# A transformer stack of six layers on one core: the loop over the batches written out

## The chip, the core and the metric

The kernel runs on one NeuronCore of a Trainium2 chip. The time is that of the device, in microseconds (us), from one launch that works through all 32 batches. Before the change the median of 3 runs is 6441.98 us (6437.12 to 6442.73). Lower is better.

## The reference

The input is x of 32 batches, each of 256 tokens by 256 features, in float32, with a context ctx of the same shape. Six residual layers follow each other, each with a layer norm behind it; a batch never reads another batch's data:

```python
x = _layernorm(x + _L0_attn_ref(x, ...))             # causal attention, 16 heads of 32
x = _layernorm(x + _L0_xattn_ref(x, ctx, ctx, ...))  # stabilized mLSTM, 8 heads
x = _layernorm(x + _L0_ffn_ref(x, ...))              # 16 columns of 64 neurons, the best one is kept
x = _layernorm(x + _L1_attn_ref(x, ...))             # Mamba: 512 channels, 16 states, a scan over time
x = _layernorm(x + _L1_xattn_ref(ctx, ctx, x, mask, ...))  # cross attention, 16 heads of 16
x = _layernorm(x + _L1_ffn_ref(x, ...))              # half of the tokens picked, attention among them
```

## The kernel before

The work on one batch is cut into steps with names such as attn0_q, mamba_u12 or moe_out, and the steps into three stages: FIRST (layers 1 to 3), SECOND (Mamba's projections and its first 12 of 16 units) and THIRD (the other units, the last two layers). One **body** does the stages of three batches at once: the first of batch b, the second of b - 1, the third of b - 2. `ORDER` is a list, written out by hand, of all steps of a body; every engine walks through the same list and issues its own part of each step. TensorE does the matrix products and transposes, ScalarE exponentials and copies out of PSUM, VectorE scans, sums and products, GpSimd a handful of additions a body (lines 1555 to 1578), SyncE's queue all transfers.

Each engine has a function `run(steps, before, k)`, which issues one body. It is called 34 times: three times with part of the steps while the pipeline fills (bodies 0 to 2), then for bodies 3 to 31 with all of `ORDER`, and twice while it drains. k is 0 or 1 in turn, the **phase**: two sets of semaphores, one counting in this body while the other is cleared. The step `turn` in the middle of the order does that: each engine empties its pipe and signals, SyncE then clears the other set and opens its gate. At the head of each body an engine waits for the gate and drains (lines 440, 866, 1189, 1549).

Bodies 3 to 30 stand in a hardware loop, on each of the five engines' instruction streams: `Fori(3, NB - 1, 2)` with NB = 32 makes 14 passes, each with two bodies (k = 1, then k = 0), lines 848, 1167, 1533, 1638 and 1753. At the end of a pass each engine adds to its counter, compares, and jumps back to the loop's start or, after the fourteenth pass, goes on. Body 31 and the two draining bodies are written out behind it. Every engine jumps on its own; there is no barrier.

In SyncE's loop the counter b is in a register, and three transfers of a body take their address from it: the context of the first stage (line 1679), that of the third (line 1723), and the store of the result (line 1726); a fourth loads the next x (line 1694, in the step ffn0_m0). The transfers of the weights that are loaded anew in each body (lines 1684 and 1687, 1 MB each) don't depend on b. The context of line 1679 is used at the step mlstm_c.

At the end of a body the last steps are those of two layer norms: VectorE line 1199 (statistics), ScalarE lines 871 and 872, VectorE line 1207, then SyncE's store. The next body begins with attn0_x on TensorE (transposes, line 446) and ScalarE (the copy of them, line 882), the projections q and k (line 455), and Mamba's units on VectorE (lines 1387, 1394, 1400) and ScalarE (line 1065).

Of the kernel before, what the change touches and what calls it, by code (L numbers as in the profile page):

```python
# [4 lines left out]
NB, T, D, P = 32, 256, 256, 128  # L5
# [147 lines left out]
def part(*stages):  # L153

    return [s for s in ORDER if s == "turn" or any(s in st for st in stages)]


def build(nc, a, out):
# [3 lines left out]
    with ctx:  # L162
# [195 lines left out]
        class Ring:  # L358
# [22 lines left out]
            def open(self, pe, name):  # L381
                i, _, before, _ = self.at[name]
                if before:
                    pe.wait_ge(self.phase.free[before[0]], before[1])
                elif self.past and self.past.last[i]:
                    before = self.past.last[i]
                    pe.wait_ge(self.past.phase.free[before[0]], before[1])
                return banks[i]
# [4 lines left out]
            def made(self, eng, name):  # L393

                i, n, _, _ = self.at[name]
                eng.wait_ge(self.phase.full[i], n)
                return banks[i]
# [31 lines left out]
        with nc.Block() as block:  # L429

            @block.tensor
            def _(pe):
# [412 lines left out]
                run(part(FIRST), [], 0)  # L845
                run(part(FIRST, SECOND), part(FIRST), 1)
                run(ORDER, part(FIRST, SECOND), 0)
                with pe.Fori(3, NB - 1, 2):
                    run(ORDER, ORDER, 1)
                    run(ORDER, ORDER, 0)  # L850
                run(ORDER, ORDER, 1)
# [5 lines left out]
            def _(act):  # L857
# [306 lines left out]
                run(part(FIRST), [], 0)  # L1164
                run(part(FIRST, SECOND), part(FIRST), 1)
                run(ORDER, part(FIRST, SECOND), 0)
                with act.Fori(3, NB - 1, 2):
                    run(ORDER, ORDER, 1)
                    run(ORDER, ORDER, 0)
                run(ORDER, ORDER, 1)  # L1170
# [5 lines left out]
            def _(dve):  # L1176
# [353 lines left out]
                run(part(FIRST), [], 0)  # L1530
                run(part(FIRST, SECOND), part(FIRST), 1)
                run(ORDER, part(FIRST, SECOND), 0)
                with dve.Fori(3, NB - 1, 2):
                    run(ORDER, ORDER, 1)
                    run(ORDER, ORDER, 0)
                run(ORDER, ORDER, 1)
# [5 lines left out]
            def _(pool):  # L1542
# [92 lines left out]
                run(part(FIRST), [], 0)  # L1635
                run(part(FIRST, SECOND), part(FIRST), 1)
                run(ORDER, part(FIRST, SECOND), 0)
                with pool.Fori(3, NB - 1, 2):
                    run(ORDER, ORDER, 1)
                    run(ORDER, ORDER, 0)  # L1640
                run(ORDER, ORDER, 1)
# [5 lines left out]
            def _(sp):  # L1647
# [102 lines left out]
                run(part(FIRST), [], 0, 0, None)  # L1750
                run(part(FIRST, SECOND), part(FIRST), 1, 1, None)
                run(ORDER, part(FIRST, SECOND), 0, 2, 0)
                with sp.Fori(3, NB - 1, 2) as b:
                    run(ORDER, ORDER, 1, b, b - 2)
                    run(ORDER, ORDER, 0, b + 1, b - 1)
                run(ORDER, ORDER, 1, NB - 1, NB - 3)
# [67 lines left out]
```

## Time and profile before

| what | value |
|---|---|
| median of 3 runs | 6441.98 us |
| the profiled execution, its own time | 6440.35 us |
| its span, first to last instruction | 6438.3 us |
| TensorE busy with products | 5224.7 us, 81% |
| VectorE busy | 4739.5 us, 74% |
| ScalarE busy | 3852.6 us, 60% |
| GpSimd busy | 274.1 us, 4% |
| 16 DMA engines, data queue | 17.9% |
| instructions in the record, all engines | 107161, of them 80260 TensorE's |
| granted TensorE clock, mean | 0.865 |

Each figure but the first two is of one execution taken by the profiler. Busy leaves out what an engine's sequencer does alone: register arithmetic, branches, waits on semaphores, issuing transfers. PEld is TensorE's weight load, which overlaps its products (PE). "issue" as a releaser of idle time means that the engine waited for nothing that the profile shows. A small q behind an engine marks its sequencer. Queues of the kind "instruction" carry the program's own code from memory to the engines. No engine is busy all the time, and the page's chain of waits reaches back over the last microseconds alone, so the length of a body has to be read from instructions that come once a body.

### The profile page before, as it was taken

What the parts mean: (1) busy time and instruction counts of PE and PEld (TensorE: products, weight loads), DVE (VectorE), ACT (ScalarE), POOL (GpSimd) and SP (SyncE); (2) the same over time, 40 slices, a digit from 0 to 9 for tenths busy, and PEclk for the clock granted to TensorE, in tenths of its full rate; (3) what the DMA queues carried; (4) which work ended last, traced back from release to release, by engine and by line L of the source; (5) the groups of instructions that cost most, each with busy time, mean ns of one, the idle gap of its engine ahead of it and who ended that gap; (6) DMA issues with size and microseconds to landing.
All of it is one profiled execution on the core that took longest, in us unless ns stands there. A gap on an engine that the chain in (4) does not pass through costs nothing. (4 is left out here: it accounts for less than half of the span.)

```text
span 6438.3 us, 107161 instructions
## 1 busy us (share of the span) xinstructions
PE 5224.7 (81%) x40130; PEld 3626.6 (56%) x40130; DVE 4739.5 (74%) x7338; ACT 3852.6 (60%) x9223; POOL 274.1 (4%) x239
## 2 busy tenths in 40 slices
PE   5788878888887888878888788888878888788865
PEld 3456655556555555555556555565555566555543
DVE  2577777777687787777777787777777877777874
ACT  3466656666555666656666556665556666556653
POOL 0000000000000000000000000000000000000000
PEclk8789888889888898888889888898888898888977
DMA  1221112221112221112211112211112212112210
GB/s 65 56 57 40 53 39 55 55 59 40 54 34 60 55 58 41 53 34 55 60 46 49 52 39 55 60 41 52 47 47 55 59 40 53 40 54 55 58 45 6
DMA packets 150544, 318.40 MB, mean 49 GB/s; under 512 B 31008, under 2 KB 98744, under 8 KB 141648
## 3 DMA queue, kind: packets, MB, share of 16 engines
q1 hardware_dynamic: 149968, 310.84, 17.9%
q8 instruction: 347, 5.69, 0.4%
q14 instruction: 229, 1.88, 0.1%
HBM read 267.69 MB, written 42.99 MB: 48 GB/s over the span
## 5 line engine op out<-in xcount | busy, mean ns | idle before, releaser
L1394 DVE TENSOR_TENSOR_SCAN second<-second 128x1024 f32<-128x1024 f32 x512 | 1158.6, 2278 | 147.5 <-ACT second L1065 144.1
L1065 ACT ACTIVATE second<-second,anew 128x255 f32<-128x255 f32 x2048 | 852.2, 504 | 10.5 <-DVE second L1394 7.7
L1387 DVE TENSOR_TENSOR second<-second 128x1024 f32<-128x1024 f32 x512 | 614.1, 1215 | 142.5 <-PE ybank L691 96.7
L1400 DVE TENSOR_TENSOR second<-second 128x1024 f32<-128x1024 f32 x512 | 614.3, 1216 | 1.3
L1098 ACT ACTIVATE third<-bank,xnm 128x256 f32<-128x256 f32 x1024 | 397.6, 478 | 279.2 <-DVE xnm L1442 272.2
L691 PE MATMUL ybank<-second,sumi 128*32 128x256 f32 x4096 | 347.3, 425 | 140.1 <-DVE second L1400 109.3
L1228 DVE TENSOR_REDUCE nmx<-bank 128x2 f32<-128x512 f32 x256 | 175.9, 687 | 296.2 <-PE bank L499 246.6
L1442 DVE TENSOR_REDUCE xnm<-bank 128x4 f32<-128x1024 f32 x256 | 309.5, 1219 | 57.9 <-PE bank L726 52.4
L927 ACT ACTIVATE first<-bank,nmx 128x256 f32<-128x256 f32 x512 | 247.3, 483 | 164.6 <-DVE nmx L1229 163.3
L455 PE MATMUL bank<-xT,wq 128*128 128x256 f32 x512 | 201.7, 578 | 142.3 <-ACT xT L882 142.3
L736 PE MATMUL bank<-ident,third 128*128 128x128 f32 x2048 | 278.7, 283 | 18.2 <-ACT first L935 8.0
L726 PE MATMUL bank<-third 32*128 32x256 f32 x2048 | 292.8, 403 | 0.0
L736 PEld LDWEIGHTS bank<-ident,third 128*128 128x128 f32 x2048 | 225.8, 143 | 90.0 <-issue 72.3
L691 PEld LDWEIGHTS ybank<-second,sumi 128*32 128x32 f32 x4096 | 97.2, 113 | 290.9 <-DVE second L1400 190.9
L1140 ACT ACTIVATE third<-bank,xnm 128x128 f32<-128x128 f32 x512 | 145.5, 369 | 192.2 <-DVE xnm L1496 192.2
L455 PEld LDWEIGHTS bank<-xT,wq 128*128 128x128 f32 x512 | 153.7, 308 | 187.3 <-ACT xT L882 152.2
L1109 ACT ACTIVATE third<-bank 128x1024 f32<-128x1024 f32 x256 | 249.3, 1010 | 5.3 <-PE bank L736 5.3
L726 PEld LDWEIGHTS bank<-third 32*128 32x128 f32 x2048 | 176.3, 185 | 123.0 <-issue 110.2
L455 PE MATMUL bank<-second,win 128*128 128x256 f32 x1024 | 240.5, 388 | 1.8 <-ACT second L882 1.8
L499 PE MATMUL bank<-first 32*128 32x256 f32 (+1 forms) x2048 | 238.5, 350 | 0.0
L882 ACT ACTIVATE third<-bank 128x256 f32<-128x256 f32 (+1 forms) x192 | 86.1, 449 | 254.3 <-PE bank L769 159.4
L1555 POOL TENSOR_TENSOR x<-x,pbr 128x512 f32<-128x512 f32 x32 | 97.8, 3057 | 3290.3 <-DVE x L1207 3290.3
(289 smaller groups left out, 11923.6 us busy)
## 6 DMA issues: line engine op xcount, KB each, us to landing
second<-dt_rows SPq DMA_DIRECT2D x512, 128.0 KB, 3.0
second<-dx_rows SPq DMA_DIRECT2D x512, 128.0 KB, 3.5
first<-in_wproj SPq DMA_DIRECT2D x32, 1024.0 KB, 6.2
first<-in_wcols SPq DMA_DIRECT2D x32, 1024.0 KB, 5.3
second<-bc_rows SPq DMA_DIRECT2D x256, 128.0 KB, 3.0
dt_rows<-second SPq DMA_DIRECT2D x128, 128.0 KB, 2.4
dx_rows<-second SPq DMA_DIRECT2D x128, 128.0 KB, 2.4
x<-in_x SPq DMA_DIRECT2D x33, 256.0 KB, 2.8
```

The costliest lines, as they stand in the source:

```text
L455: last = mm(bk[:, m * n:(m + 1) * n], w[:, k, (m0 + m) * P:(m0 + m + 1) * P], src[:, k, 0:n], start=(k == 0), stop=(k == kt - 1))
L691: last = mm(ybank[32 * g:32 * g + 32, 0:T], sumi[:, :], hs[k % 2][:, g, :], start=(ng == 0), stop=(ng == NP - 1))
L726: last = mm(bk[:, m * T:(m + 1) * T], xqm[o:o + 32, m, j, qt * P:(qt + 1) * P], xkT[o:o + 32, j, :], start=False, stop=(m == 1), skip_grou ...
L736: last = pe.transpose(bk[:, m * P:(m + 1) * P], xpr[:, u % 2, m * T + k * P:m * T + (k + 1) * P], ident[:, :])
L927: A(d[:, (h + 1) * T:(h + 2) * T], bk[:, 0:T], ACT.Exp, bias=nmx[:, p % 2, h:h + 1])
L1065: last = A(dA[k % 2][:, g, 1:T], dtR[ct % 2][:, g, 1:T], ACT.Exp, scale=anew[:, 4 * ct + g, ng:ng + 1])
L1098: last = A(xpr[:, u % 2, (m0 + m) * T:(m0 + m + 1) * T], bk[:, m * T:(m + 1) * T], ACT.Exp, bias=xnm[:, u % 2, m0 + m:m0 + m + 1])
L1109: A(xpT[:, g % 2, :, :, qt * P:(qt + 1) * P], pair.rearrange("p k (m q) -> p k m q", m=4), ACT.Copy).then_inc(ring.free(f"xTA{u}"), 1)
L1387: TTn(hs[k % 2], dxR[ct % 2], brep[:, ng, :].unsqueeze(1).to_broadcast([P, 4, T]), ALU.mult).then_inc(sig("dBx_ready"), 1)
L1394: dve.tensor_tensor_scan(flat, dA[k % 2].rearrange("p g t -> p (g t)"), flat, 0.0, ALU.mult, ALU.add).then_inc(sig("scanned"), 1)
L1400: TTn(hs[k % 2], hs[k % 2], crep[:, u % NP, :].unsqueeze(1).to_broadcast([P, 4, T]), ALU.mult).then_inc(sig("hc_ready"), 1)
L1442: dve.tensor_reduce(xnm[:, u % 2, :], pair.rearrange("p b (m k) -> p (b m) k", m=2), AX.X, ALU.max, negate=True).then_inc(sig("score_max"), 1)
```

## The change

On all five engines the hardware loop becomes a Python loop, so that `run` is called for each body and the program holds 34 bodies in a row. The instructions of a body and their order stay. In SyncE's stream b is then a number, and the addresses of the transfers are constants. The counter, the comparison and the jump go.

```diff
@@ -845,7 +845,7 @@
                 run(ORDER, part(FIRST, SECOND), 0)
-                with pe.Fori(3, NB - 1, 2):
+                for _ in range(3, NB - 1, 2):
                     run(ORDER, ORDER, 1)
                     run(ORDER, ORDER, 0)
                 run(ORDER, ORDER, 1)
@@ -1164,7 +1164,7 @@
-                with act.Fori(3, NB - 1, 2):
+                for _ in range(3, NB - 1, 2):
@@ -1530,7 +1530,7 @@
-                with dve.Fori(3, NB - 1, 2):
+                for _ in range(3, NB - 1, 2):
@@ -1635,7 +1635,7 @@
-                with pool.Fori(3, NB - 1, 2):
+                for _ in range(3, NB - 1, 2):
@@ -1750,7 +1750,7 @@
                 run(ORDER, part(FIRST, SECOND), 0, 2, 0)
-                with sp.Fori(3, NB - 1, 2) as b:
+                for b in range(3, NB - 1, 2):
                     run(ORDER, ORDER, 1, b, b - 2)
                     run(ORDER, ORDER, 0, b + 1, b - 1)
                 run(ORDER, ORDER, 1, NB - 1, NB - 3)
```

## Rows read from the trace of the kernel before

**Rows 1.** GpSimd in order of time: start, us, engine, line, operation; line 1555.

```profile
673.00 3.18 POOL L1555 TENSOR_TENSOR x<-x,pbr 128x512 f32<-128x512 f32 x1 [100.94 <-DVE x L1207]
...
864.11 3.17 POOL L1555 TENSOR_TENSOR x<-x,pbr 128x512 f32<-128x512 f32 x1 [101.03 <-DVE x L1207]
...
1062.09 3.18 POOL L1555 TENSOR_TENSOR x<-x,pbr 128x512 f32<-128x512 f32 x1 [101.32 <-DVE x L1207]
...
1253.26 3.18 POOL L1555 TENSOR_TENSOR x<-x,pbr 128x512 f32<-128x512 f32 x1 [101.08 <-DVE x L1207]
...
5731.40 3.17 POOL L1555 TENSOR_TENSOR x<-x,pbr 128x512 f32<-128x512 f32 x1 [103.31 <-DVE x L1207]
...
5922.65 3.17 POOL L1555 TENSOR_TENSOR x<-x,pbr 128x512 f32<-128x512 f32 x1 [101.05 <-DVE x L1207]
...
6113.80 3.17 POOL L1555 TENSOR_TENSOR x<-x,pbr 128x512 f32<-128x512 f32 x1 [101.03 <-DVE x L1207]
```

**Rows 2.** All engines in order of time, from body 4 to body 5, over the loop's jump.

```profile
915.63 0.72 PEld L446 LDWEIGHTS bank<-ident,x 128*128 128x128 f32 x4 [3.27 <-issue]
...
915.79 0.20 ACT L872 ACTIVATE rsB<-lnB 128x2 f32<-128x2 f32 x1
...
916.80 0.41 SPq L1726 DMA_DIRECT2D out<-yB  x1
917.92 0.39 SPq L1679 DMA_DIRECT2D first<-in_ctx  x1
...
919.68 2.36 DVE L1387 TENSOR_TENSOR second<-second 128x1024 f32<-128x1024 f32 x2 [2.91 <-issue]
922.40 0.60 ACT L882 ACTIVATE xT<-bank 128x512 f32<-128x512 f32 x1 [6.41 <-issue]
...
929.58 3.62 PE L455 MATMUL bank<-xT,wk 128*128 128x256 f32 x16
```

**Rows 3.** The same view, from body 30 to body 31, which stands behind the loop.

```profile
5971.52 0.42 PEld L446 LDWEIGHTS bank<-ident,x 128*128 128x128 f32 x4 [0.62 <-issue]
...
5974.33 0.20 ACT L872 ACTIVATE rsB<-lnB 128x2 f32<-128x2 f32 x1
...
5974.67 0.60 ACT L882 ACTIVATE xT<-bank 128x512 f32<-128x512 f32 x1
...
5975.33 0.41 SPq L1726 DMA_DIRECT2D out<-yB  x1
5975.47 2.36 DVE L1387 TENSOR_TENSOR second<-second 128x1024 f32<-128x1024 f32 x2 [0.16 <-issue]
5975.96 0.37 SPq L1679 DMA_DIRECT2D first<-in_ctx  x1
...
5981.58 3.62 PE L455 MATMUL bank<-xT,wk 128*128 128x256 f32 x16
```

**Rows 4.** Branch instructions of TensorE and ScalarE: ns min/median/max, first and last start.

```profile
L848 PEldq COMPARE_BRANCH  x14: 79/3598/3882, 911.7 to 5970.3; - x14
...
L1167 ACTq COMPARE_BRANCH  x14: 40/45/45, 915.9 to 5974.4; - x14
```

**Rows 5.** Waits over the span: us in total, times, longest.

```profile
ACT xT L882 <- issue: 82.4, 14, 6.8
```

**Rows 6.** Busy time, granted clock and DMA share of two bodies, windows from start to end.

```profile
core 0: us, PE busy (x) PEld busy (x) DVE busy (x) ACT busy (x) POOL busy (x), PEclk, DMA share, GB/s
...
917.90:1115.30 197.40, 163.23 (x1255) 113.67 (x1256) 148.42 (x230) 121.20 (x291) 8.28 (x6) 0.86 0.18 49
1115.30:1307.00 191.70, 160.15 (x1254) 111.35 (x1252) 147.50 (x229) 118.92 (x286) 8.28 (x6) 0.88 0.19 51
```

**Rows 7.** DMA queues within 5979 to 6165 us.

```profile
q8 instruction: 10, 0.16, 0.4%
```

**Rows 8.** DMA queues of instructions over the span: packets, MB, share.

```profile
q8 instruction: 347, 5.69, 0.4%
q14 instruction: 229, 1.88, 0.1%
```

## The prediction

> **What bounds the kernel now.** I read the views in this order: the page, for the totals; GpSimd's instructions in order of time, for how long a body takes; then all engines' instructions in order of time across two places where one body ends and the next begins; then the branch instructions of each engine, the waits put down to "issue", and the instruction fetches.
>
> GpSimd's addition of line 1555 runs once a body, at the same step of each, so the distance of two of them is the length of a body. Counted from 0, the addition at 673.00 is that of body 3, the loop's first. From body 3 to 4, still in the first pass of the loop, the reader finds 191.11 us; from 4 to 5, 864.11 to 1062.09, it is 197.98; from 5 to 6, up to 1253.26, it is 191.17 [rows 1]. The 26 intervals from 673.00 to 5731.40 take 5058.40 us, 194.55 in the mean, or 389.11 for each pass of the loop with its two bodies. So two lengths alternate, some 191.2 and 197.9. The long ones are those that hold the jump from the loop's end back to its start. That it isn't the parity (the two bodies of a pass use other semaphores) is shown by the end of the loop: the seam between bodies 30 and 31 has the same parity, but there the branch falls through, and the interval across it (5922.65 to 6113.80) is 191.15 us [rows 1].
>
> Rows 2 are a seam with a jump, rows 3 the one without, the same instructions in each. I take the start of ScalarE's last step of the old body (line 872, rsB) as zero in both. Without the jump ScalarE takes the new body's transposed x from PSUM (line 882) 0.34 us later; with it, 6.61 us later, and the profile puts 6.41 us of idle time down to "issue", that is to nothing that it shows [rows 2, 3]. TensorE's transposes of x (line 446) start 2.81 us before zero without the jump, and 0.16 before with it, after 3.27 us of "issue"; VectorE's first product (line 1387) comes after 0.16 us of "issue" without, and 2.91 with the jump [rows 2, 3]. Three engines thus stand still at once, and the last to come back is ScalarE. TensorE's second projection (line 455 from wk) starts 7.25 us after zero in rows 3 and 13.79 in rows 2: the whole kernel is 6.54 us late there, and no other work lies beside it.
>
> What stalls is the arrival of instructions at the target of the jump. TensorE's compare-and-branch lasts 79 ns where it isn't taken and 3598 in the median [rows 4]; ScalarE's own record of it lasts 45 ns [rows 4], but the idle time follows it. SyncE is the control: it jumps too, and from its store to its next load (lines 1726 and 1679) pass 1.12 us with the jump and 0.63 without [rows 2, 3], a difference of 0.49 us with no 3 us stall in it. Its body is some dozens of instructions, those of the other three are hundreds, so what SyncE jumps to can still be at hand. The fetches have queues of their own. I take q8 for TensorE's: it moved 5.69 of 7.57 MB, 75% [rows 8], and 80260 of the 107161 instructions, 75%, are TensorE's. In a straight stretch of 186 us it fetched 10 blocks while the body ran at its 191 us [rows 7]. Fetching as such is hidden in straight code; what isn't is the fetch that nobody could start before the jump was taken.
>
> **The change part by part.**
>
> Removed: 14 compare-and-branch instructions and 14 additions on each engine, and with them 13 jumps (the fourteenth falls through, hence the 79 ns [rows 4]). The price of one, three ways: by ScalarE's idle time, 6.41 - 0.14 = 6.27 us (0.14 is what lies between the end of line 872, 5974.33 + 0.20, and 5974.67) [rows 2, 3]; by TensorE's second projection, 6.54, which has in it what its first projection ran slower after the long idle time; by the body's length, 197.98 - 191.17 = 6.81, or over all, 389.11 - 2 x 191.2 = 6.71 us [rows 1]. I take the last, since it holds whatever a late start costs or gets back later in the body. As a check, the waits over the whole span give ScalarE 82.4 us of "issue" at this line in 14 places [rows 5], one more than there are jumps, so at most 82.4 / 13 = 6.34 a seam. So 13 x 6.71 = 87.2 us. Bounds: 13 x 6.34 = 82.4 us from below; from above, 5058.40 - 26 x 191.11 = 89.5 us, with the shortest straight interval as the body's length [rows 1].
>
> The branch that falls through, once: its addition and itself are inside the 0.14 us between two ScalarE instructions [rows 3]. Between 0 and 0.14 us; I take 0.1.
>
> Changed: SyncE's addresses. In the loop its loads of lines 1679 and 1723 and its store of line 1726 go by a register; after, by constants. Its store takes 0.41 us in both rows 2 and rows 3 (the latter is still in the loop). What the address arithmetic costs is at most the 0.49 us of the seam, and it stands on SyncE alone. The cover: the context that line 1679 loads is wanted by TensorE tens of us later (it was issued at 917.92, its transposes are the step mlstm_c, more than thirty steps further in the order), and the store's landing is asked for at the next turn. If that cover were gone it would be 13 x 0.49 = 6.4 us of gain, never a loss. I take 0.
>
> Added: nothing that runs. The same instructions come, but each body has addresses of its own, so that a straight stream is fetched over the whole span in place of one that is broken 13 times. The loop was fetched anew in every pass already, as the number of packets shows, so the traffic doesn't grow: the jump's discarded fetches go. The nearest rows for the price of a straight body are four whole intervals, 191.11, 191.17, 191.15 and, from 5731.40 to 5922.65, 191.25 [rows 1]; they lie in the first, the second and the last pass of the loop, and the fourth leads out of it into the written-out tail. Bounds per body: -0.06 and +0.08 us around 191.17, over 26 bodies -1.6 to +2.1 us. I take 0.
>
> TensorE's clock: the interval with the jump shows 0.86 granted in the mean, the one after it 0.88 [rows 6]; so less idle time did not cost clock in this trace, and the engine, no longer standing still for 6 us, has less reason to fall to its 1.2 GHz level. This gain is in the 6.71 already.
>
> Sum: the profiled execution took 6440.35 us, 6438.3 of it span and 2.05 around it. Its span after: 6438.3 - 87.2 - 0.1 = 6351.0, its time 6353.1. The median of the runs is 6441.98, that is 1.6 above the profiled one, which gives 6441.98 - 87.3 = 6354.7; I say 6355. The bounds of the terms: 6441.98 - 89.5 - 6.4 - 1.6 = 6344.5, and 6441.98 - 82.4 + 2.1 = 6361.7.
>
> What is late next: at a straight seam ScalarE is held by nothing but its own work; the body is then as the other bodies are, bound by the chain between TensorE, VectorE and ScalarE, at 191.2 us.
>
> A page of the Trainium skill bears on the seam. "Runtime: NRT & Kernel Launch", section "Instruction fetch mechanics", says that a taken branch whose target isn't in the two pages held must fetch the page before anything goes on, and that crossing a block boundary in straight code is mostly hidden. The trace agrees with both: 6.41 us of idle time after the jump, 0.14 without it [rows 2, 3]. By its word "mostly" something could remain at a crossing; that is the third case below.
>
> **The rivals.**
>
> *Half of each stall stays.* The 6.4 us of ScalarE are about twice TensorE's 3.27 and VectorE's 2.91 [rows 2], as if it met two fetches in a row, the second because the body's beginning lies near the end of a block. If quick progress at a body's start, and not the jump, caused the second, then 13 x 3.2 us stay and 13 x 3.5 = 45.7 go: 6396 us. Against it: the straight seam of rows 3 and the interval 1062.09 to 1253.26 [rows 1] show no such rest.
>
> *Slower: exposed fetches in straight code.* In the loop block boundaries fall at the same instructions in every pass; written out, they fall at other places in each of 34 bodies, also where an engine runs many short instructions, or where a transfer of a megabyte (lines 1684 and 1687) fills the DMA engines. If a fetch came late there, it would cost what it costs after a jump, 3.27 us [rows 2]; once in every body on the engine that is last, 34 x 3.27 = 111 us, so 6355 + 111 = 6466 us. It decides from 87.2 / 34 = 2.6 us a body on. Against it: the four straight intervals stand at different places of the stream and differ by 0.14 us [rows 1], and a TensorE block lasts 186 / 10 = 19 us there [rows 7] against 3.3 for a late fetch.
>
> *It does nothing: only the branch is saved.* If the stall sat in the gate and drain that begin each body, it would stay when the branch goes. Then 14 x 0.1 us at most are saved, 6440.6 us, no change. Against it: the seam of rows 3 has the same gate and drain, and no stall. The Trainium skill's "Advanced Engine Details and Errata", section "Control Flow Timing", has about 108 ns for a compare-and-branch, which by itself would give this case; the 3598 ns of [rows 4] speak against taking it for a jump that leaves the held code.
>
> **How the numbers follow.** All stalls go: 0.88, 6355 us, by itself 6344.5 to 6361.7. Half stay: 0.04, 6396. Exposed fetches: 0.05, 6466. Nothing: 0.03, 6441. The first alone holds over 8 in 10; I widen its upper end by one exposed fetch of 3.27 us in one of thirty-four bodies or two, to 6367, and keep 6344 below. A difference of 0.2%, 12.9 us, is about what a measurement of this kernel can tell from none: faster by more 0.92 (the first two cases), within 0.03, slower 0.05.
>
> **What would show it.** Right, if GpSimd's additions of line 1555 stand 191.1 to 191.3 us apart in all bodies from 3 to 31; if ScalarE's "issue" at line 882 (82.4 us) is gone from the waits; if no compare-and-branch is left but SyncE's own at the end; if fetch packets are no more than before, rather some tens fewer, as each jump threw some away. The size of the term is wrong if bodies are equal but not 191.2. The straight-stream step is wrong if bodies have different lengths with "issue" idle time at moving places; the reading of the seam is wrong if every second interval stays near 198 us.

## The result, and the profile after

| | before | after |
|---|---|---|
| median | 6441.11 us, 4 runs | 6355.42 us, 4 runs (6354.29 to 6357.34) |
| the profiled execution | 6440.35 us | 6357.34 us |
| its span | 6438.3 us | 6355.6 us |
| granted TensorE clock, mean | 0.865 | 0.871 |
| TensorE busy with products | 5224.7 us | 5207.9 us |
| VectorE, ScalarE busy | 4739.5, 3852.6 us | 4738.8, 3852.9 us |

The ratio of after to before is 0.9868, with a 95% interval of 0.9851 to 0.9885: the kernel became 85.7 us faster. The forecast was 6355 us, 87.0 us less than the median of 3 runs known then, 6441.98.

GpSimd's addition of line 1555 again, in order of time, in the kernel after; it answers to [rows 1]:

```profile
675.53 3.17 POOL L1555 TENSOR_TENSOR x<-x,pbr 128x512 f32<-128x512 f32 x1 [100.95 <-DVE x L1207]
...
866.69 3.17 POOL L1555 TENSOR_TENSOR x<-x,pbr 128x512 f32<-128x512 f32 x1 [101.07 <-DVE x L1207]
...
1057.80 3.17 POOL L1555 TENSOR_TENSOR x<-x,pbr 128x512 f32<-128x512 f32 x1 [101.03 <-DVE x L1207]
...
1248.93 3.18 POOL L1555 TENSOR_TENSOR x<-x,pbr 128x512 f32<-128x512 f32 x1 [101.04 <-DVE x L1207]
...
2587.01 3.18 POOL L1555 TENSOR_TENSOR x<-x,pbr 128x512 f32<-128x512 f32 x1 [101.08 <-DVE x L1207]
...
2780.99 3.18 POOL L1555 TENSOR_TENSOR x<-x,pbr 128x512 f32<-128x512 f32 x1 [103.55 <-DVE x L1207]
...
2972.61 3.18 POOL L1555 TENSOR_TENSOR x<-x,pbr 128x512 f32<-128x512 f32 x1 [103.23 <-DVE x L1207]
...
5648.72 3.18 POOL L1555 TENSOR_TENSOR x<-x,pbr 128x512 f32<-128x512 f32 x1 [101.03 <-DVE x L1207]
...
5842.70 3.17 POOL L1555 TENSOR_TENSOR x<-x,pbr 128x512 f32<-128x512 f32 x1 [103.59 <-DVE x L1207]
...
6034.35 3.18 POOL L1555 TENSOR_TENSOR x<-x,pbr 128x512 f32<-128x512 f32 x1 [103.22 <-DVE x L1207]
```

Body 4 to body 5, where the jump stood, now takes 191.11 us in place of 197.98, and all bodies are alike, but for two places: from 2587.01 to 2780.99 it is 193.98 us, and the next one 191.62; from 5648.72 on it is 193.98 and 191.65. Over the same 26 intervals as before, 675.5 to 5648.7, the distance shrank from 5058.40 to 4973.2 us, by 85.2. That holds one of the two longer places, which costs 193.98 + 191.62 - 2 x 191.15 = 3.3 us; without it the thirteen jumps would have given back 88.5 us, 6.8 each. The spans differ by 82.7: 85.2, less 2.5 us by which body 3's addition comes later (675.53 after, 673.00 before), less 3.2 for the second longer place (5648.72 to 6034.35, against 5731.40 to 6113.80), and 3.2 more behind it (the tail takes 321.3 us, and took 324.5).

The seam of bodies 4 and 5 in the kernel after, all engines in order of time; it answers to [rows 2]:

```profile
915.50 0.42 PEld L446 LDWEIGHTS bank<-ident,x 128*128 128x128 f32 x4 [0.59 <-issue]
...
918.35 0.20 ACT L872 ACTIVATE rsB<-lnB 128x2 f32<-128x2 f32 x1
...
918.68 0.60 ACT L882 ACTIVATE xT<-bank 128x512 f32<-128x512 f32 x1
...
919.35 0.40 SPq L1726 DMA_DIRECT2D out<-yB  x1
919.48 2.36 DVE L1387 TENSOR_TENSOR second<-second 128x1024 f32<-128x1024 f32 x2 [0.16 <-issue]
919.79 0.47 SPq L1679 DMA_DIRECT2D first<-in_ctx  x1
```

On the three engines that had stood still it is the straight seam of [rows 3], within 0.04 us: ScalarE takes the transposed x 0.33 us after its line 872 starts, VectorE has 0.16 us of "issue", and TensorE's transposes start 2.85 us ahead. The waits put down to "issue" (us in total, times, longest) say the same of the whole span; ScalarE had 82.4 us at this line before [rows 5]:

```profile
DVE second L1387 <- issue: 5.2, 32, 0.2
...
ACT xT L882 <- issue: 0.8, 2, 0.4
```

The queues that fetch instructions (packets, MB, share) moved less than in [rows 8], 21 and 48 packets less (the runs with one loop each, below, show which engines they belong to):

```profile
q8 instruction: 326, 5.34, 0.4%
q14 instruction: 181, 1.48, 0.1%
```

A packet of q8 is 5.34 MB / 326 = 16.4 KB, one of q14 1.48 MB / 181 = 8.2 KB. The Trainium skill's "Runtime: NRT & Kernel Launch", section "Instruction fetch mechanics", has refills of 16 KiB; for TensorE's queue the trace agrees with it by its packets. On the other queue a packet is half as large, and there the measurement decides; whether a refill is one such packet or two no run here shows.

**The two longer bodies.** TensorE and the other engines are within 0.4 us of other bodies until some 90 us after the addition; then four transposes and eight products of TensorE (line 455 on xwk) take 1.05 and 3.16 us, in place of 0.60 and 1.89. Windows of 10 us at the same place in body 12 and in body 13 (the columns are those of [rows 6]):

```profile
2485.80:2495.80 10.00, 10.00 (x84) 7.84 (x83) 4.81 (x10) 8.89 (x20) 0.12 (x1) 1.00 0.50 145
2677.00:2687.00 10.00, 10.00 (x75) 7.56 (x74) 4.26 (x8) 8.28 (x20) 0.43 (x1) 0.83 0.50 133
```

TensorE is busy the whole 10 us in both, but finishes 84 products in one and 75 in the other: the granted clock is 1.00 in the first and 0.83 in the second, which has a stretch at the 1.2 GHz level in it. VectorE and ScalarE have no idle time put down to "issue" there, so it is no late fetch. This place accounts for about half of the 3.3 us: behind it ScalarE's steps come some 1.8 us later in body 13 than in body 12. The rest is lost later. In the 30 us from 160 us after the addition on, where the clock is low in every body, its mean is 0.67 in body 13 and 0.71 in body 12, and the body ends 2.8 us late; 0.5 us more goes in the next one (191.62 us). Why the low stretch is longer there is not shown.

### The profile page after: what moved, and what is told of

Same layout as the page of the kernel before. It is cut to its first block and busy times, and to the rows that moved or that the text cites. A ratio compares the mean times of both kernels' runs of the same rounds, so it can differ in the third digit from the quotient of the medians.

```text
span 6355.6 us, 106816 instructions
## 1 busy us (share of the span) xinstructions
PE 5207.9 (82%) x40130; PEld 3612.9 (57%) x40130; DVE 4738.8 (75%) x7338; ACT 3852.9 (61%) x9223; POOL 274.1 (4%) x239
## 3 DMA queue, kind: packets, MB, share of 16 engines
q8 instruction: 326, 5.34, 0.4%
q14 instruction: 181, 1.48, 0.1%
## 5 line engine op out<-in xcount | busy, mean ns | idle before, releaser
L1140 ACT ACTIVATE third<-bank,xnm 128x128 f32<-128x128 f32 x512 | 145.5, 370 | 191.2 <-DVE xnm L1496 191.2
```

## The experiments

Eleven runs of ten kernels. In the diffs a line of "..." marks what is left out.

**One engine at a time.** Four kernels, in each of which the loop stays on some engines and the others are written out. The first three:

```diff
 # e1_act_loop: as the changed kernel, but on ScalarE
-                for _ in range(3, NB - 1, 2):
+                with act.Fori(3, NB - 1, 2):
 # e2_pe_loop: on TensorE
+                with pe.Fori(3, NB - 1, 2):
 # e3_dve_loop: on VectorE
+                with dve.Fori(3, NB - 1, 2):
```

> ScalarE alone keeps the loop, the other four engines are written out. Theory (the jump's target must be fetched, and ScalarE, which meets two fetches in a row, is the last to come back and sets the seam): nearly the whole cost returns, 13 x about 6.4 us, so some 6355 + 82 = 6437 us; odd intervals of GpSimd's line 1555 near 197.5 us. Rival (the seam costs that much only because all engines stand still together): well below, say 6355 + 13 x 3 = 6394 us or less.

Measured: 6441.38 us, ratio to before 0.9995 (0.9985 to 1.0004). ScalarE's jumps alone give the whole time back. But the working behind the 6437 was only half right. The seam of bodies 4 and 5 in this kernel:

```profile
921.57 0.20 ACT L872 ACTIVATE rsB<-lnB 128x2 f32<-128x2 f32 x1
...
922.70 2.36 DVE L1387 TENSOR_TENSOR second<-second 128x1024 f32<-128x1024 f32 x2 [0.16 <-issue]
...
926.98 0.60 ACT L882 ACTIVATE xT<-bank 128x512 f32<-128x512 f32 x1 [5.21 <-issue]
...
933.07 3.62 PE L455 MATMUL bank<-xT,wk 128*128 128x256 f32 x16
```

From line 872 to TensorE's second projection (line 455 on wk) there are 11.50 us, against 7.25 at the straight seam of [rows 3] and 13.79 in [rows 2]. The seam itself costs 4.25 us, not 6.5. ScalarE is back 5.41 us after line 872, 5.07 later than at the straight seam, as its "issue" wait is 5.21 us here and was 6.41 when three engines jumped (68.7 us over the span, against 82.4); and TensorE's first projection (wq) behind it takes 5.60 us, where it takes 6.42 at the straight seam. So a fetch takes ScalarE longer when the other engines fetch too; no run tried why. The intervals of line 1555 are 197.9 us all the same. The rest is lost some 90 and 110 us after the addition, by TensorE's clock: beside body 5, TensorE is 4.2 us late ahead of the first of these places, 5.8 behind it and 6.6 behind the second. The first of these places in body 4, which holds the jump, and in body 5, which doesn't:

```profile
959.90:969.90 10.00, 10.00 (x48) 8.11 (x49) 2.20 (x7) 9.21 (x20) 1.84 (x2) 0.83 0.42 108
1157.80:1167.80 10.00, 10.00 (x84) 7.81 (x83) 4.77 (x10) 8.93 (x20) 0.16 (x1) 1.00 0.52 127
```

The granted clock is 0.83 in the one and 1.00 in the other; the products in the two windows are not all the same ones, as body 4 is 4 us late by then. So 2.4 us of the price of a jump on ScalarE alone come by a clock that falls tens of microseconds later. In the kernel before it is not so: there the lateness is 6.55 us behind the seam, and the clock is 1.00 from 70 to 150 us after the addition with the jump and without.

> TensorE alone keeps the loop. Theory: TensorE jumps early, its transposes of x (line 446) start 2.65 us later than at a straight seam and so end about 0.95 us after ScalarE's line 872, where ScalarE could take them 0.34 us after it; 0.6 to 1.2 us a jump, so 6355 + 8 to 16 = 6363 to 6371 us. Rival (TensorE's 3.6 us branch is the seam's price): 6355 + 13 x 3.3 = 6398 us.

Measured: 6378.69 us, ratio 0.99 (0.9884 to 0.9917): 13 jumps cost 23.3 us, 1.8 each, between the two readings. The trace has two kinds of jump. At all of them TensorE comes back late:

```profile
914.65 0.72 PEld L446 LDWEIGHTS bank<-ident,x 128*128 128x128 f32 x4 [3.19 <-issue]
...
914.90 0.20 ACT L872 ACTIVATE rsB<-lnB 128x2 f32<-128x2 f32 x1
...
915.87 0.60 ACT L882 ACTIVATE xT<-bank 128x512 f32<-128x512 f32 x1 [0.77 <-PE bank L446]
...
922.47 3.62 PE L455 MATMUL bank<-xT,wk 128*128 128x256 f32 x16
```

ScalarE takes x 0.97 us after line 872, 0.63 late, and the second projection starts 7.57 us after it, 0.32 late. This is less than the theory's least, and even that is made up: a body with a jump and the one behind it take 382.3 us together where the clock doesn't fall (191.25 and 191.08 from 1634.60 on), as two straight bodies do. The body with the jump shown above, however, takes 194.01 us, one with the same jump four bodies later 191.25:

```profile
863.22 3.17 POOL L1555 TENSOR_TENSOR x<-x,pbr 128x512 f32<-128x512 f32 x1 [101.04 <-DVE x L1207]
...
1057.23 3.17 POOL L1555 TENSOR_TENSOR x<-x,pbr 128x512 f32<-128x512 f32 x1 [103.58 <-DVE x L1207]
...
1634.60 3.18 POOL L1555 TENSOR_TENSOR x<-x,pbr 128x512 f32<-128x512 f32 x1 [103.25 <-DVE x L1207]
...
1825.85 3.18 POOL L1555 TENSOR_TENSOR x<-x,pbr 128x512 f32<-128x512 f32 x1 [100.85 <-DVE x L1207]
```

The difference is the place 90 us in, once more, where the clock is 0.83 in the first body and 1.00 in the second:

```profile
953.20:963.20 10.00, 10.00 (x75) 7.56 (x74) 4.26 (x8) 8.28 (x20) 0.45 (x1) 0.83 0.49 134
1724.60:1734.60 10.00, 10.00 (x83) 7.77 (x82) 4.53 (x10) 9.17 (x21) 0.40 (x1) 1.00 0.50 134
```

Eight of the thirteen jumps were followed by such a body, 8 x 3.3 = 26.4 us. A ninth such body is the one from 5669 us on, behind no jump, which the written-out kernel has too; that kernel has one more of its own, so seven more here, 7 x 3.3 = 23.1 us, stand against the 23.3 measured. Stalling TensorE for 3 us thus costs nothing in itself here, and 1.8 us a jump by the clock.

> VectorE alone keeps the loop. Theory: its product of line 1387 comes 2.75 us late, but it waits 2.35 us for TensorE some steps on, so 0.4 to 1 us a jump is left: 6355 + 5 to 13 = 6360 to 6368 us. Rival (VectorE is the bound there and every microsecond counts): 6355 + 13 x 2.75 = 6391 us.

Measured: 6357.36 us, ratio 0.9866 (0.985 to 0.9882), no more than the written-out kernel within the runs' spread (6352.62 to 6360.77). Both readings were too high: VectorE does come back late (engine's instructions in order of time):

```profile
924.66 2.36 DVE L1387 TENSOR_TENSOR second<-second 128x1024 f32<-128x1024 f32 x2 [2.40 <-issue]
...
932.78 1.23 DVE L1387 TENSOR_TENSOR second<-second 128x1024 f32<-128x1024 f32 x1
```

The first row is its product behind the jump, after 2.40 us of "issue" (2.91 in [rows 2], with three engines jumping). The second is the next product of the same line, four instructions further on, before which it has no idle time; at the straight seam of bodies 30 and 31 in the kernel before it waits 2.35 us there for TensorE. The late start is made up in that gap, and VectorE's jumps are free here. Over the span its "issue" time at this line is 34.6 us (5.2 in the written-out kernel), 29.4 / 13 = 2.3 a jump.

> SyncE and GpSimd keep the loop (with SyncE's register addresses), the three others are written out. Theory: no cost, 6355 us within 3, as neither is on the path and neither stalls at its jump; the cost of the register addresses was put at 0. Rival (address registers or these jumps carry a part): up to 13 x 0.49 = 6.4 us more, 6361 us.

```diff
 # e4_sp_pool_loop: as the changed kernel, but on GpSimd and SyncE
+                with pool.Fori(3, NB - 1, 2):
...
+                with sp.Fori(3, NB - 1, 2) as b:
```

Measured: 6355.26 us, ratio 0.9865 (0.9849 to 0.9882). The two engines' jumps and SyncE's register addresses cost nothing that the runs (6353.87 to 6360.84) can tell, as the prediction put it.

The fetch queues of these four kernels show whose code is fetched anew. q8 has 347 packets where TensorE loops (the kernel before, e2_pe_loop) and 326 where it doesn't, so it is TensorE's, as the prediction took it. q14 has 181 packets in the written-out kernel, 215 when ScalarE loops, 210 when VectorE does, and 166 when SyncE and GpSimd do: 181 + 34 + 29 - 15 = 229, the number of the kernel before. The three engines that stall fetch more with a loop than without, by some two packets a jump; SyncE and GpSimd fetch less, so part of their code is not fetched anew in each pass.

**The fetch itself.** The kernel before, with the head of ScalarE's loop placed elsewhere in the instruction stream, and with announced jumps:

```diff
 # e5_act_slot0
-                with act.Fori(3, NB - 1, 2):
+                with act.bass.Fori(3, NB - 1, 2, engines=bass.OrderedEngineSet([act.engine]), head_slot={act.engine: 0}):
 # e6_hint: on each of the five engines, here ScalarE
+                with act.bass.Fori(3, NB - 1, 2, engines=bass.OrderedEngineSet([act.engine]), hint_back_edge=True):
 # e7_hint_slot0: on each of the five engines, here ScalarE
+                with act.bass.Fori(3, NB - 1, 2, engines=bass.OrderedEngineSet([act.engine]), hint_back_edge=True, head_slot={act.engine: 0}):
```

> The kernel before, with ScalarE's loop moved so that its first instruction is the first of a fetch block; nothing else. Theory (ScalarE's 6.4 us are two fetches one after the other, because its loop begins a few instructions ahead of a block's end): one fetch is left, ScalarE back 3.1 to 3.4 us after its jump, the price of a jump falls from 6.7 to 3.3 or 3.6 us, 6442 - 13 x 3.2 = 6400 us (6396 to 6404). Rival (6.4 us is what a jump costs ScalarE, wherever it lands): 6442 us.

Measured: 6399.07 us, ratio 0.9932 (0.9916 to 0.9949), as the theory has it. The same seam, and the wait over the span:

```profile
920.54 0.71 PEld L446 LDWEIGHTS bank<-ident,x 128*128 128x128 f32 x4 [3.21 <-issue]
...
920.76 0.20 ACT L872 ACTIVATE rsB<-lnB 128x2 f32<-128x2 f32 x1
...
924.09 0.60 ACT L882 ACTIVATE xT<-bank 128x512 f32<-128x512 f32 x1 [3.13 <-issue]
```

```profile
ACT xT L882 <- issue: 40.7, 14, 3.3
```

ScalarE is back 3.33 us after line 872, not 6.61, and its "issue" time has halved from 82.4 to 40.7 us. The forecast for two fetches, one after the other, was 6400 us, and that for a fixed price 6442. So the 6.4 us were two fetches, and the second was there because of where the loop's first instructions lay; that this was the end of a fetch block is the reading on which the run was built, as no view shows the blocks' ends. The placing of the code alone was worth 44 us. What is left of the price, 194.5 - 191.2 = 3.3 us a jump, is that of one fetch, now on three engines at once.

> The kernel before, with an instruction at the head of each pass that announces the jump at its end, on all five engines; the loops stay where they were. Theory (what costs is a fetch that nobody could start before the jump): TensorE's and VectorE's stalls go; ScalarE's first fetch goes, its second, of the block behind the announced one, stays if only the target's block is fetched ahead: 6442 - 13 x 3.3 = 6399 us; if both come ahead, 6356. Rival (the jump itself costs, whatever is held): 6442 us or a little more for the added instructions.

Measured: 6359.12 us, ratio 0.9871 (0.9854 to 0.9887). The fetches go, and the second block on ScalarE comes ahead too: of the two readings of the theory the second (6356 us) holds.

```profile
912.78 0.42 PEld L446 LDWEIGHTS bank<-ident,x 128*128 128x128 f32 x4 [0.59 <-issue]
...
915.62 0.21 ACT L872 ACTIVATE rsB<-lnB 128x2 f32<-128x2 f32 x1
...
916.36 0.60 ACT L882 ACTIVATE xT<-bank 128x512 f32<-128x512 f32 x1 [0.53 <-issue]
```

ScalarE is back 0.74 us after line 872, with 0.53 us of "issue", and the intervals of line 1555 are 191.1 and 191.2 us all through the loop. On TensorE the instruction that announces the jump and the jump (ns min/median/max):

```profile
L848 PEldq BRANCH_PREFETCH_HINT  x14: 31/31/40, 529.3 to 5499.5; - x14
...
L848 PEldq COMPARE_BRANCH  x14: 88/352/395, 911.6 to 5881.4; - x14
```

The announcement lasts 31 ns, and the jump 352 in the median, where it was 3598 [rows 4]. The jumps are all still there, so what costs isn't the jump but a fetch that could not start in time.

> The announced jumps of the run e6_hint, and each engine's loop begins at the start of a fetch block. Theory: no fetch is exposed at a jump, so the loop runs as the written-out program does, 6355 to 6358 us. Rival (a loop can't be as fast as straight code): at least 13 x 0.3 = 4 us over that, 6360 us or more.

Measured: 6351.1 us, ratio 0.9857 (0.984 to 0.9873). This is 4 us under the written-out kernel, and the next two runs set the two side by side.

> The changed kernel once more, on the same chip as the announced loop, as the measure for it: 6355 us within 3.

> The loop with announced jumps once more, beside the written-out program. Theory (equal but for how often TensorE's clock falls in the middle of a body, 3.3 us each time): 6350 to 6355 us, not more than 5 us under the written-out one. Rival (the announced loop is slower when measured side by side): over 6357 us.

Measured: 6357.16 us for the written-out kernel (0.9868, 0.9852 to 0.9885) and 6355.06 us for the loop with announced jumps (0.9865, 0.9849 to 0.9882). The loop with announced jumps is as fast as the written-out program; the 4 us of the first time don't come back. Between the profiled executions of the two times, 4.8 us lie ahead of any jump (the first addition of line 1555 stands at 131.2 us in e7_hint_slot0 and at 136.0 in e11_hint_slot0_again). That a loop can't be as fast as straight code is refuted.

Behind its end, where the announced jump isn't taken, this loop has a stall all the same. VectorE, in the interval from body 30 to 31:

```profile
DVE nmx L1228 <- issue: 3.1, 1, 3.1
```

That interval is 194.5 us long in e7_hint_slot0 and 200.4 in e11_hint_slot0_again (3.2 us of "issue"), where TensorE's clock is also at 0.50 for the 10 us from 5928.4 on, in place of 1.00. ScalarE has one wait of 1.6 to 1.7 us put down to "issue" in the same interval (line 928), in both of them and in e6_hint, whose interval is 192.4 us. Neither stands at its line in the kernel before or in the written-out one.

> Seven passes of four bodies on TensorE, ScalarE, VectorE and GpSimd (SyncE keeps fourteen of two), so 6 taken jumps in place of 13. Theory (a fixed price for each jump): 7 x 6.6 = 46 us less than before, 6396 us (6393 to 6399). ScalarE's loop begins at the same place, so each jump left costs the same. Rival (the price depends on the length of the loop's code, or on how often the code is met): another slope, 6442 or 6355.

```diff
 # e8_loop4: on TensorE, ScalarE, VectorE and GpSimd
-                with act.Fori(3, NB - 1, 2):
-                    run(ORDER, ORDER, 1)
-                    run(ORDER, ORDER, 0)
+                with act.Fori(3, NB - 1, 4):
+                    for _ in range(2):
+                        run(ORDER, ORDER, 1)
+                        run(ORDER, ORDER, 0)
```

Measured: 6396.44 us, ratio 0.9929 (0.9912 to 0.9945), against the theory's 6396. Six jumps are left, and ScalarE's wait (its line is 883 in this kernel) has fallen from 82.4 us in the same measure:

```profile
ACT xT L883 <- issue: 37.2, 7, 6.6
```

The price of a jump is the same for a pass twice as long: 46.8 us for seven of them, 6.7 each.

**Straight code elsewhere.**

```diff
 # e9_shifted: as the changed kernel; 64 drains on ScalarE and VectorE, 100 on TensorE
+                for _ in range(64):
+                    act.drain()
                 act.wait_ge(loaded, 16 * NLOAD)
```

> The written-out program with 64 pipe drains ahead of all else on ScalarE and on VectorE and 100 on TensorE, at a time when these engines wait for the weights. Every later instruction stands that much further in its fetch blocks. Theory (in straight code no fetch is exposed, wherever the blocks end): 6355 us within 3, all bodies 191.1 to 191.2 us apart from those few in which TensorE's clock falls once more. Rival (the written-out program happened to lie well, and other positions expose fetches): single bodies longer by some 3 us with idle time put down to issue, up to 6355 + 34 x 3.3 = 6467 us.

Measured: 6358.73 us, ratio 0.9873 (0.9857 to 0.989), beside 6357.16 for the unshifted kernel in the same session. The intervals are again 191.1 us, with a single pair of 190.3 and 191.9, one of 194.0 and 191.6 and a last one of 194.6, and the one wait over 1 us put down to "issue" that is new, 1.1 us on ScalarE, stands alone, at 2235 us in a body of 191.1 us: even if it was a fetch, it cost nothing. So no block's fetch was seen to cost time in the straight program at either set of positions.

## Why the prediction was right, and where it was not

The time (6355 forecast, 6355.42 measured) and the direction were right, the closeness of the one by luck (below), and the cause that it named is shown: TensorE, ScalarE and VectorE stood still at each taken jump for the instructions at its target. Announcing the jump removes the stall and leaves the jump (e6_hint); placing the target removes one of ScalarE's two fetches (e5_act_slot0); fewer jumps cost proportionally less (e8_loop4); and the engines that stall are those that fetch anew (the packets of the runs with one loop each).

**The price of a jump**, 6.71 us, from the lengths of the bodies. By the kernel after it is 85.2 / 13 = 6.55 net of the one slow-clock place in these intervals, 6.8 gross; e8_loop4 gives 6.7. The lower bound from ScalarE's idle time alone, 6.34, was a bound, as said.

**Which engine sets the seam.** The prediction had ScalarE as the last to come back; e1_act_loop shows that its jumps alone bring the whole time back. That sum, though, isn't one of idle time: with ScalarE alone the seam costs 4.25 us, and the clock takes the rest later. For TensorE's and VectorE's jumps alone the expectations were off both ways: VectorE's are free, and TensorE's cost about twice what was expected, all of it by the clock.

**SyncE's addresses at nothing, the straight stream at nothing.** Both held, by e4_sp_pool_loop and by the 191.1 us of the bodies in the kernel after and in e9_shifted. That the loop was fetched anew in every pass holds for TensorE, ScalarE and VectorE and not for all of SyncE's and GpSimd's code, which takes 15 packets more when written out. Of the four straight intervals, that of 191.25 us lies inside the last pass, and it is the one of 191.15 that leads out of the loop; the bounds stay.

**The rivals.** That half of each stall stays is out by the seam of the kernel after (its 13 x 3.5 is 45.5, not 45.7, which changes nothing). It was near the truth in one respect, that ScalarE met two fetches in a row; their cause was the place of the jump's target, as e5_act_slot0 shows. Exposed fetches in straight code didn't appear. That only the branch is saved is out; the 108 ns that the Trainium skill's "Advanced Engine Details and Errata", section "Control Flow Timing", has for a compare-and-branch lie near the 79 ns of the branch not taken [rows 4], and the 3598 ns of the one taken hold what it waits for besides.

**The step that missed** is the one on TensorE's clock: "this gain is in the 6.71 already", and bodies of 191.1 to 191.3 us throughout. Twice in the profiled execution after the clock fell at a place of the body where it doesn't fall in others, and stayed low for longer near the body's end, 3.3 us each in all. The forecast had no term for this, in either direction. In the profiled execution these 6.6 us, and 2.5 us of a later first body, stand against 1.3 us that the jumps gave beyond the forecast's 87.2 and against the shorter tail; the spans differ by 82.7 us, where 87.3 were forecast. The runs' medians differ by 85.7. So that the median agrees within half a microsecond is luck: errors of some microseconds offset each other.

What stays open: why TensorE's clock falls at this place in some bodies and not in others. It seems to follow small shifts in time (eight of thirteen jumps in e2_pe_loop; two of 28 bodies in the kernel after, the same two in both of its traces; one in e3_dve_loop and in e4_sp_pool_loop; none in the loops of e6_hint and e7_hint_slot0), but no run here varied that alone. Nor is it known what puts the first body 4.7 us earlier in some executions.

## What to carry to other kernels

A hardware loop with hundreds or thousands of instructions a pass can pay for each taken jump with a late fetch, here 3.3 us, or 6.4 with an unlucky place of the target, where the short loops of SyncE and GpSimd paid nothing; look for idle time put down to "issue" on several engines at once, right behind a compare-and-branch, and compare with a seam that has no jump. Divide it by the length of a pass first: 6.7 us of 389 are 1.7% here. Writing the loop out and announcing its jump bring the same gain, and the second leaves the program as short as it was; and an engine's stall is worth what the engines behind it lose, which for VectorE here was nothing.

## What the runs showed that I had not expected

- A stall's price can come due later: 3 us of standing still on TensorE made the seam 0.3 us late, which was made up again, and cost, in eight of thirteen cases, 3.3 us by the clock: about half through a granted clock of 0.83 in place of 1.00 in a window some 40 us behind the seam, the rest through a longer low stretch near the body's end.
- The place of a loop's head in the instruction stream was worth 44 us on one engine (6443.2 to 6399.1 us), with not one instruction of the work changed.
- An announced jump costs 31 ns for the announcement and leaves 0.53 us of "issue" on ScalarE; behind the last pass, where it isn't taken, VectorE had one stall of 3.1 us, in both traces of e7_hint_slot0's kernel, and ScalarE one of 1.6 us in these and in e6_hint's. I read them as the fetch of the code behind the loop, which the announcement had displaced; no run tried that apart.
- VectorE can come 2.3 us late thirteen times without any effect on the time.
